# A two-layer decoder on eight cores: the tail of the first layer in another order, ternary weights by halves, one Hadamard level as matmuls, and the experts' input turned before it is normalised

## The chip, the cores and the metric

The kernel runs on the 8 cores of one Trainium2 chip. Each core takes one half of the tokens of one of the four batches of 256 tokens; in the first layer the two cores of a batch both compute all 256 tokens, since the second layer's attention needs them as keys. There are no messages between cores. The time is that of the slowest core in device microseconds. A core has a matmul engine (PE, with its weight loads as PEld), a vector engine (DVE), an activation engine (ACT), a general engine (POOL) and a queue that issues transfers (SP). Each runs its own list of instructions in order, and they wait for each other on semaphores that the code names.

## The reference, cut to what matters

```python
x = _layernorm(x + _L0_attn_ref(x, ...))                 # 32 heads of 8, causal with decay, then a sigmoid gate
x = _layernorm(x + _L0_xattn_ref(ctx_512, x, ...))       # "mixing": x is an adjacency; + gamma * sparse top-76 graph
x = _layernorm(x + _L0_ffn_ref(x, w_gate, w_up, w_down)) # ternary weights, Hadamard-rotated 8-bit activations
x = _layernorm(x + _L1_attn_ref(x, ...))
x = _layernorm(x + _L1_xattn_ref(x, ctx_512, ctx_512))
x = _layernorm(x + _L1_ffn_ref(x, router, gate_up, down))# 8 experts, the best 2 of each token

def h_bitlinear(x, w):
    xq = act_quant(fwht(x))      # Hadamard transform of the row, then round(x * 127 / max|x|)
    wq = weight_quant(w)         # scale = mean|w|;  clip(round(w / scale), -1, 1) * scale
    return jnp.einsum('bsh,oh->bso', xq, wq)
h_bitlinear(jax.nn.silu(h_bitlinear(x, w_gate)) * h_bitlinear(x, w_up), w_down)   # 256 -> 1024 -> 256
```

## The kernel before

The first layer handles two tiles of 128 tokens, called a = 0 and 1. All of it is written out by hand: the order of the calls at the foot of each engine's block is the order of that engine's queue, and nothing else decides it.

**Mixing.** `attended(a)` (DVE) applies the attention gate and takes the statistics of a tile's norm, `norm_root` (POOL) makes 1/sqrt(var), `graph(a)` (PE) adds the sparse graph to its transpose, `with_graph(a)` (DVE, L905) joins both and `graph_stats(a)` takes the next statistics. `root_and_guard(a)` (POOL, L808 to L811) makes the next root and a lower bound for the quantiser.

**FFN, in.** Tile a is transposed (`turn_tokens`), copied (`tokens`, ACT), rotated by a Hadamard matrix on PE (`rotate`), and `quantise(a)` (DVE, L926 to L931) finds the largest entry of each token and rounds into R1. R1 is transposed and copied as bf16; `gate_up(a)` (L520) multiplies by the ternary weights TGT and TUT; `gate` (ACT, L671) and `product` (DVE, L937) make the hidden row of 1024.

**Ternary weights.** For each of the three matrices ACT sums |w| (`absolute`), PE sums over partitions, DVE scales (`scale`), ACT takes a sign (`not_under`, 128x2048) and DVE compares and takes the minimum (`ternary`, L919, 128x2048). The last reads two tensors of SBUF.

**FFN, hidden.** The transform of 1024 columns is three levels of sums and differences over blocks of 128 columns (DVE `total_of` L745, `difference` L740 on DVE and POOL, the last level L961 on DVE and L842 on POOL), then eight transposes (`turn_hidden`, L533), copies (`hidden`, ACT), and eight matmuls with a 128x128 Hadamard matrix (`rotate_hidden`, L540; each float32 matmul shows as two records). `quantise_hidden(a)` (L966 to L970) finds the maximum of 1024 columns and the scale, `rounded_hidden` rounds, and eight transposes (L552), copies and `down(a)` (L562) follow. `residual(a)` (L989) reads its result, and the norms of both tiles end the layer at a barrier.

**Second layer.** Causal attention, then cross attention, then the experts. There DVE adds the residual (L1574), takes statistics, POOL makes the root, DVE normalises into XE (L164), PE transposes XE (L1451), ACT copies it to XT, and PE computes the router's logits (L1457) and all eight experts' products (L1462).

**Warm matmuls.** `keep_clock(n)` issues n matmuls of zeros whose result nobody reads.

Of the kernel before, what the change touches and what calls it, by code (L numbers as in the profile page):

```python
# [16 lines left out]
P = 128  # L17
B, S, D = 4, 256, 256
# [227 lines left out]
def layer0(M):  # L246
# [5 lines left out]
    HJ = FJ // 2  # L252
    with ExitStack() as local:
# [3 lines left out]
        def each(name, shape, dt=F32):  # L257
# [49 lines left out]
         scale_sb, tern_gate, tern_up, tern_d, a_done, aT, signs, mixed, guard, am1, scaled) = sems(M, *(  # L307
# [3 lines left out]
             "scale_sb tern_gate tern_up tern_d a_done aT signs mixed guard am1 scaled").split())  # L311
# [9 lines left out]
        def xbank(a):  # L321
            return bank(M, 6 + a)

# [26 lines left out]
        def _(pe):  # L350
# [103 lines left out]
            weigh(1)  # L454
            score_pair(6)
            weigh(2)
            weigh(3)
            score_pair(8)
            weigh(4)
            weigh(5)  # L460
            turn_sums(0)
            score_pair(10)
            weigh(6)
            turn_back(0)
            weigh(7)
            weigh(8)
            weigh(9)
            pe.wait_ge(ld_gate, 16)
            by_token("g", 1, 0, g_ps)
            pe.wait_ge(ld_o, 32)  # L470
            mix(0)
            weigh(10)
            pe.wait_ge(summed_act, 1)
            pe.wait_ge(summed_dve, 1)
            nc.tensor.matmul(bank(M, 2)[:, 0:2], ONE[:, :], SUMS[:, 0:2], start=True, stop=True).then_inc(total, 1)
            weigh(11)

            def graph(i):

                if i:  # L480
                    pe.wait_ge(g_sb, 1)
                nc.tensor.matmul(bank(M, i)[:, 0:S], M.IDF, SIG[:, i, :], start=True, stop=False)
                for j in range(TPS):
                    last = nc.tensor.matmul(bank(M, i)[:, j * P:(j + 1) * P], SIG[:, j, i * P:(i + 1) * P], M.IDF,
                                            start=False, stop=j == TPS - 1)
                last.then_inc(aT, 1)

            def keep_clock(n):

                for _ in range(n):  # L490
                    nc.tensor.matmul(bank(M, 5), M.WARM[:, 0:P], M.WARM[:, :], start=True, stop=True)
# [20 lines left out]
            def gate_up(a):  # L512
                pe.wait_ge(q1T, a + 1)
                for half in range(2):
                    if a:
                        pe.wait_ge(hg, half + 1)
                    for k, w in enumerate((M.TGT, M.TUT)):
                        pe.wait_ge(tern_up if k else tern_gate, 1)
                        for c in range(CH):
                            last = nc.tensor.matmul(bank(M, 2 * k + half), Q1T[a][:, c, :], w[:, c, half * HF:(half + 1) * HF],  # L520
                                                    start=c == 0, stop=c == CH - 1)
                        last.then_inc(gu, 1)

            def turn_hidden(a):
                pe.wait_ge(added, 5 * (a + 1))
                pe.wait_ge(subbed, 3 * (a + 1))
                pe.wait_ge(subbed_pool, 3 * (a + 1))
                if a:
                    pe.wait_ge(hg, 4)
                for half in range(2):  # L530
                    for j in range(HJ):
                        at = (half * HJ + j) * P
                        last = nc.tensor.transpose(hbank(a, half)[:, j * P:(j + 1) * P], HB_[a][:, at:at + P], M.IDF)  # L533
                    last.then_inc(hT, 1)

            def rotate_hidden(a):
                for half in range(2):
                    pe.wait_ge(hT_sb, 2 * a + half + 1)
                    for j in range(HJ):
                        last = nc.tensor.matmul(hbank(a, half)[:, j * P:(j + 1) * P], HT[a][:, half * HJ + j, :], M.HAD[:, P:2 * P],  # L540
# [14 lines left out]
            def down(a):  # L555
                pe.wait_ge(tern_d, 1)
                for j in range(FJ):
                    if j == HJ and a:
# [6 lines left out]
            pe.wait_ge(a_done, TPS)  # L565
            graph(0)
# [7 lines left out]
            mix(1)  # L574
            graph(1)
            keep_clock(5)
            turn_rounded(0)
            turn_tokens(1)
            keep_clock(2)
            rotate(1)  # L580
            pe.wait_ge(mixed, TPS)
            keep_clock(4)
            gate_up(0)
            turn_rounded(1)
            keep_clock(2)
            gate_up(1)
            keep_clock(6)
            pe.wait_ge(summed_act, 2)
            nc.tensor.matmul(xbank(0)[:, 0:1], ONE[:, :], SUMS[:, 2:3], start=True, stop=True).then_inc(total, 1)
            turn_hidden(0)  # L590
            rotate_hidden(0)
            turn_hidden(1)
            rotate_hidden(1)
            turn_hidden_rounded(0)
            turn_hidden_rounded(1)
# [4 lines left out]
        def _(act):  # L600
# [52 lines left out]
            def not_under(k):  # L653

                act.wait_ge(scale_sb, 2 if k == 2 else 1)
                nc.scalar.activation(OVER[k][:, :], RAW[k][:, :], ACT.Sign, bias=HALVES[:, k:k + 1]).then_inc(signs, 1)
# [10 lines left out]
            def gate(a):  # L667
                act.wait_ge(scaled, 2 * a + 1)
                for half in range(2):
                    act.wait_ge(gu, 4 * a + 2 * half + 1)  # L670
                    nc.scalar.activation(T[a][:, half * HF:(half + 1) * HF], bank(M, half), ACT.Silu,  # L671
                                         scale=SC[a][:, 4:5]).then_inc(tanhd, 1)
# [29 lines left out]
            affine(0)  # L702
            gates(0)
            exponentials(10)
            exponentials(11)
            act.wait_ge(weighed, len(STEPS))
# [964 lines left out]
```

## Time and profile before

| | |
|---|---|
| runs before | 149.8 and 150.96 us, median 150.38 us |
| profiled execution | 149.0 us; span of its slowest core, core 5, 147.3 us |
| spans of the eight cores | 145.2 to 147.3 us |
| busy on core 5 | PE 115.0 (78%), PEld 73.2 (50%), DVE 91.7 (62%), ACT 67.7 (46%), POOL 44.1 us (30%) |
| end of mixing and FFN (from the first graph product to the last norm of the layer) | about 31.7 to 73.0 us on core 5 |
| experts (from the end of cross attention) | about 125 to 145 us |

The spans of engines overlap, so the busy shares say little of the bound: in the FFN the vector engine is busy nearly throughout, in the experts the matmul engine is. The granted clock of PE in the profile is 1.0 (2.4 GHz) or 0.5 (1.2 GHz); a number between is a stretch with some of both.

### The profile page before, as it was taken

Reading aid. Unit: us, or ns where it says so; the run is one execution under the profiler, and the core shown is the slowest. Engines: PE = TensorE matmul, PEld = TensorE weight load, DVE = VectorE, ACT = ScalarE, POOL = GpSimd, SP = SyncE. Lnnn points to the kernel's source line nnn. Section 1 sums busy time; section 2 is a strip of 40 time slices with the busy share of each in tenths; the row PEclk is TensorE's granted clock in tenths of the full one; section 3 lists DMA queues with packets and bytes.
Section 4 is the critical chain, followed back from the end, with each engine's and each line's share of the span. In section 5 each row is a group of like instructions: output and inputs, shape, how many; then the busy total and the mean of one; then the engine's idle time right before and its main releaser. Section 6 shows DMA issues by size and latency. Waiting matters only on the chain. (4 is left out here: it accounts for less than half of the span.)

```text
span 147.3 us, 2562 instructions; the slowest of 8 cores (145.2 to 147.3 us)
## 1 busy us (share of the span) xinstructions
PE 115.0 (78%) x974; PEld 73.2 (50%) x974; DVE 91.7 (62%) x237; ACT 67.7 (46%) x109; POOL 44.1 (30%) x82
## 2 busy tenths in 40 slices
PE   6999979984957949929199979850789977999960
PEld 2654435763732439818199537630655433354650
DVE  0039998959775999993543494346797651535631
ACT  3078899677846407655013204450336675012310
POOL 6056896026678564200592000002000000200002
PEclk9999999999999995986757999999569999999999
DMA  3998999898000000000000000000000000000001
GB/s 117 219 324 286 330 319 305 274 345 311 16 7 2 0 0 0 0 0 0 0 4 0 0 2 4 0 0 0 4 0 0 0 4 0 0 0 0 4 0 36
DMA packets 3180, 10.74 MB, mean 73 GB/s; under 512 B 608, under 2 KB 1120, under 8 KB 2528
## 3 DMA queue, kind: packets, MB, share of 16 engines
q1 hardware_dynamic: 3168, 10.57, 22.6%
q8 instruction: 8, 0.13, 0.3%
q14 instruction: 4, 0.03, 0.1%
HBM read 10.44 MB, written 0.13 MB: 72 GB/s over the span
## 5 line engine op out<-in xcount | busy, mean ns | idle before, releaser
L157 POOL TENSOR_SCALAR RS<-AG 128x1 f32<-128x1 f32 x7 | 1.7, 238 | 81.1 <-DVE AG L147 81.1
L634 ACT ACTIVATE PR<-PS,NEAR 128x1024 f32<-128x1024 f32 x12 | 12.8, 1120 | 0.8 <-PE PS L396 0.8
L1545 DVE TENSOR_REDUCE x_NM<-PS 128x4 f32<-128x1024 f32 x8 | 9.7, 1223 | 2.7 <-PE PS L1377 2.7
L1495 ACT ACTIVATE x_PR<-PS 128x512 f32<-128x512 f32 x16 | 8.6, 597 | 2.3 <-PE PS L1390 2.0
L788 POOL TENSOR_SCALAR_AFFINE_SELECT PR<-PR 128x1024 f32<-128x1024 f32 x8 | 8.6, 1095 | 0.7 <-ACT PR L634 0.6
L1368 PE MATMUL PS<-IDB,QS 128*128 128x128 bf16 x32 | 4.0, 272 | 5.1 <-DVE QS L178 5.1
L396 PE MATMUL PS<-QM,QK 32*128 32x512 f32 x48 | 6.8, 639 | 1.3 <-ACT PR L634 1.3
L416 PE MATMUL PS<-PR,VM 128*32 128x128 f32 x192 | 6.7, 276 | 0.7 <-ACT PR L634 0.6
L1462 PE MATMUL PS<-GU,x_XT 128*128 128x512 f32 x16 | 7.1, 597 | 0.0
L1210 ACT ACTIVATE c_PR<-PS 128x768 f32<-128x768 f32 x4 | 3.0, 809 | 8.7 <-PE PS L1136 8.7
L416 PEld LDWEIGHTS PS<-PR,VM 128*32 128x32 f32 x192 | 4.8, 109 | 4.3 <-issue 1.7
L1377 PE MATMUL PS<-KX,x_Q 128*128 128x256 bf16 x32 | 6.6, 346 | 0.3 <-ACT x_Q L1487 0.3
L883 DVE MAX8 M<-TK 128x8 f32<-128x256 f32 x18 | 6.7, 411 | 0.0
L1390 PE MATMUL PS<-x_Q,KX 128*128 128x512 bf16 x16 | 5.1, 383 | 1.8 <-ACT x_Q L1503 0.7
L887 DVE MATCH_REPLACE8 TK<-M,TK 128x256 f32<-128x256 f32 x16 | 6.4, 407 | 0.0
L1368 PEld LDWEIGHTS PS<-IDB,QS 128*128 128x128 bf16 x32 | 3.2, 128 | 6.0 <-DVE QS L178 5.5
L854 DVE TENSOR_SCALAR QM<-QK,NEAR 128x512 f32<-128x512 f32 x2 | 1.3, 698 | 7.5 <-ACT QK L604 7.5
L540 PE MATMUL PS<-CST,PR 128*128 128x128 f32 x32 | 5.4, 340 | 0.3 <-ACT PR L677 0.2
L1271 DVE TENSOR_REDUCE c_NMX<-PS 128x4 f32<-128x1024 f32 x4 | 4.7, 1218 | 1.5 <-PE PS L1105 1.5
L540 PEld LDWEIGHTS PS<-CST,PR 128*128 128x128 f32 x32 | 5.1, 250 | 0.9 <-ACT PR L677 0.9
L354 PE MATMUL PS<-WARM 128*128 128x512 bf16 x10 | 4.4, 632 | 1.2 <-DVE WARM L850 1.2
L552 PE MATMUL PS<-NEAR,PR 128*128 128x128 f32 x16 | 3.1, 352 | 2.8 <-ACT PR L682 2.8
(266 smaller groups left out, 289.8 us busy)
## 6 DMA issues: line engine op xcount, KB each, us to landing
GU<-in_GU SPq DMA_DIRECT2D x1, 2048.0 KB, 16.5
RAW<-in_gate SPq DMA_DIRECT2D x1, 1024.0 KB, 10.2
RAW<-in_up SPq DMA_DIRECT2D x1, 1024.0 KB, 12.8
RAW<-in_down SPq DMA_DIRECT2D x1, 1024.0 KB, 15.7
DN<-in_DN SPq DMA_DIRECT2D x1, 1024.0 KB, 18.1
CST<-in_const SPq DMA_DIRECT2D x1, 645.0 KB, 17.7
FIRST<-in_first SPq DMA_DIRECT2D x1, 512.0 KB, 4.2
WQ<-in_WQ SPq DMA_DIRECT2D x1, 512.0 KB, 17.3
```

Source lines behind the costliest of these rows:

```text
L396: nc.tensor.matmul(bank(M, 2 * (s % 3) + g % 2), KT[rows, o, kt * P:(kt + 1) * P], QM[rows, :, o, qt * P:(qt + 1) * P], start=True, stop=T ...
L416: last = nc.tensor.matmul(bank(M, 6 + qt)[32 * i:32 * i + 32, chunk * P:(chunk + 1) * P], VM[:, kt, V_AT[m] + chunk, i, :], PR[:, s, g % 2 ...
L540: last = nc.tensor.matmul(hbank(a, half)[:, j * P:(j + 1) * P], HT[a][:, half * HJ + j, :], M.HAD[:, P:2 * P], start=True, stop=True)
L634: nc.scalar.activation(PR[:, s, :, :, :].rearrange("p g i q -> p (g i q)"), bank(M, 2 * (s % 3), 2), ACT.Exp, bias=bias, scale=0.125).then ...
L788: nc.gpsimd.affine_select(out=v, in_=v, compare_op=ALU.is_ge, fill=0.0, base=0, pattern=[[0, 2 * I0], [1, P]], channel_multiplier=-1).then ...
L883: done[i] = t.inc(nc.vector.max(M8[:, i, :], TK[:, i, :] if k else SIM[:, i, :]))
L887: done[i] = t.inc(nc.vector.match_replace(TK[:, i, :], M8[:, i, :], TK[:, i, :] if k else SIM[:, i, :], LOWEST))
L1368: last = nc.tensor.transpose(bank(M, at).bitcast(BF16)[:, g * P:(g + 1) * P], pair, M.IDB[:, :])
L1377: last = nc.tensor.matmul(out[:, (g % 2) * S:(g % 2 + 1) * S], Q1[:, j, g, :], KX[:, half, j, :], start=True, stop=True)
L1462: last = nc.tensor.matmul(bank(M, EXPERTS + b), XT[:, c, :], M.GU[:, b, c, :], start=c == 0, stop=c == CH - 1)
L1495: nc.scalar.activation(PR[n % 3][:, kt, :, :].rearrange("p g q -> p (g q)"), bank(M, score_bank(n) + kt), ACT.Exp, scale=DX ** -0.5).then_ ...
L1545: nc.vector.tensor_reduce(NM[:, n // 2 * 2 * GX + n % 2:(n // 2 + 1) * 2 * GX:2], bank(M, 2 * (n % 2), 2).rearrange("p (g k) -> p g k", g=GX),
```

## The change

No operand of the first layer's weights or tokens changes; the transfers are the same. The parts:

1. **Second half of attention.** `weigh(2)` goes ahead of `score_pair(6)`, `turn_sums(0)` ahead of `weigh(4)`, the first gate product, the product of the weight sums and `mix(0)` move up, the DVE sum over one weight matrix goes from round 6 to round 7 of the top-76 search, and `exponentials(10)` goes ahead of `gates(0)`.
2. **Ternary gate and up weights** are made in halves of 512 hidden columns. The first half of TUT is made between `attended(0)` and `with_graph(0)`, the halves of TGT after `graph_stats(0)` and after `attended(1)`, the second half of TUT after `graph_stats(1)`. `gate_up(a, half)` waits for its halves; that of tile 0, half 0 moves ahead of `turn_tokens(1)`. The down weights are made in halves of rows, one after each `quantise_hidden`.
3. **The guard** (two POOL instructions) becomes one DVE instruction in `quantise`, which waits for the root.
4. **Hadamard levels.** Tile 0 has two levels on DVE and POOL. The third is done by PE: `rotate_hidden_sums` makes sixteen matmuls in place of eight, in pairs that accumulate +H and +H or -H. `product(1, 0)` and `product(1, 1)` come right after the second level of tile 0.
5. **`quantise_hidden`** reduces the two halves apart, each as soon as it is there, with two more one-column instructions.
6. **Experts.** PE turns Y itself (matmul with the identity), and adds the mean as two matmuls of the broadcast mean with minus the identity; the factor 1/sqrt(var) goes into ACT's scales and the final weight. XE is made on POOL, for the residual alone. Warm matmuls there: 6 in place of 14. The FFN's warm matmuls are dealt out anew (21 in place of 19).

```diff
             def turn_hidden(a):
...
+            def rotate_hidden_sums():
+                pe.wait_ge(hT_sb, 2)
+                for half, sign in ((0, P), (1, 3 * P)):
+                    for j in range(HJ):
+                        out = hbank(0, half)[:, j * P:(j + 1) * P]
+                        nc.tensor.matmul(out, HT[0][:, j, :], M.HAD[:, P:2 * P], start=True, stop=False)
+                        last = nc.tensor.matmul(out, HT[0][:, HJ + j, :], M.HAD[:, sign:sign + P], start=False, stop=True)
+                    last.then_inc(h2, 1)
...
+            def ternary(k, half, out, n, done):
+                dve.wait_ge(scale_sb, 1)
+                dve.wait_ge(signs, n)
+                nc.vector.scalar_tensor_tensor(out[:, :, half * HF:(half + 1) * HF], columns(RAW[k][:, :], half), HALVES[:, k:k + 1],
+                                               columns(OVER[k], half), ALU.is_gt, ALU.min).then_inc(done, 1)
...
             def quantise(a):
+                dve.wait_ge(M.rooted, 2 * a + 2)
+                link(dve, t, nc.vector.tensor_scalar(GUARD[:, a:a + 1], VAR[:, a:a + 1], M.RS[:, a:a + 1], EPS / 127, ALU.mult, ALU.mult))
...
+            keep_clock(6)
+            pe.wait_ge(o_sb, 2)
+            for c in range(CH):
+                nc.tensor.matmul(bank(M, TURNED)[:, c * P:(c + 1) * P], Y[:, 0, c * P:(c + 1) * P], M.IDF, start=not c, stop=False)
+            pe.wait_ge(two, 2)
+            pe.wait_ge(M.stats, NORMS_BEFORE + 2)
+            mean = M.AG[:, 0, 0:1].broadcast_to([P, P])
+            for c in range(CH):
+                last = nc.tensor.matmul(bank(M, TURNED)[:, c * P:(c + 1) * P], mean, NEG_ID[:, :], start=False, stop=c == CH - 1)
```

**DVE, from the second tile's mixing to its quantiser, before.** Y is the tile's row, RS the root, AG the statistics, TUT and TGT the ternary weights, f_SC the quantiser's scales, f_R the rounded row, PR the hidden rows.

```order
L147 BN_AGGR AG<-ST 128x2 [waits dve_links_2]
L905 SCALAR_TENSOR_TENSOR Y<-Y,RS,PS 128x256 [waits aT_4,rooted_3]
L144 BN_STATS ST<-Y 128x6 [waits mixed_4]
L147 BN_AGGR AG<-ST 128x2 [waits dve_links_2]
L919 SCALAR_TENSOR_TENSOR TUT<-RAW,HALVES,QM 128x2048 [waits signs_4,scale_sb_4]
L926 TENSOR_REDUCE f_SC<-PS 128x1 [waits yh_5]
L928 TENSOR_SCALAR f_SC<-f_SC,GUARD 128x1 [waits guard_4,dve_links_2]
```

And the same stretch now:

```order
L147 BN_AGGR AG<-ST 128x2 [waits dve_links_2]
L964 SCALAR_TENSOR_TENSOR TGT<-RAW,HALVES,QM 128x2x512 [waits signs_4,scale_sb_4]
L950 SCALAR_TENSOR_TENSOR Y<-Y,RS,PS 128x256 [waits aT_4,rooted_3]
L144 BN_STATS ST<-Y 128x6 [waits mixed_4]
L147 BN_AGGR AG<-ST 128x2 [waits dve_links_2]
L964 SCALAR_TENSOR_TENSOR TUT<-RAW,HALVES,QM 128x2x512 [waits signs_4,scale_sb_4]
L990 TENSOR_TENSOR PR<-PR,PS 128x512 [waits gu_5,tanhd_5]
L978 TENSOR_SCALAR GUARD<-VAR,RS 128x1 [waits rooted_3]
```

A half of a ternary matrix now stands between the statistics and the instruction that uses their root, the one behind the second statistics is half as long, and tile 0's first product has come ahead of tile 1's quantiser.

**DVE, after the first products of the hidden rows, before.** The rows with f_SC are `quantise_hidden`.

```order
L937 TENSOR_TENSOR PR<-PR,PS 128x512 [waits gu_5,tanhd_5]
L745 TENSOR_TENSOR PR<-PR 128x512 [waits subbed_pool_5,subbed_5,added_5]
L961 TENSOR_TENSOR PR<-PR 128x256
L745 TENSOR_TENSOR PR<-PR 128x256 [waits hg_5]
L937 TENSOR_TENSOR PR<-PR,PS 128x512 [waits gu_5,tanhd_5]
```

And now:

```order
L776 TENSOR_TENSOR PR<-PR 128x2x128 [waits subbed_5]
L990 TENSOR_TENSOR PR<-PR,PS 128x512 [waits gu_5,tanhd_5] x2
L781 TENSOR_TENSOR PR<-PR 128x256 [waits hg_5] x2
L776 TENSOR_TENSOR PR<-PR 128x256 [waits hg_5]
L781 TENSOR_TENSOR PR<-PR 128x2x128 [waits subbed_pool_5,added_5]
```

The last level of tile 0 (L745 of 512 and L961 of 256 columns) is gone from DVE, and both products of tile 1 follow at once.

**PE, ahead of the experts, before.** x_XE is the normalised row, WARM the zeros.

```order
L1440 MATMUL PS<-NEAR,x_CN 128x128 x2
L1446 MATMUL PS<-WARM 128x512 x14
L1451 MATMUL PS<-NEAR,x_XE 128x128 [waits x_done_7]
L1451 MATMUL PS<-NEAR,x_XE 128x128
L1446 MATMUL PS<-WARM 128x512 x2
```

And now:

```order
L1516 MATMUL PS<-NEAR,x_CN 128x128 x2
L1522 MATMUL PS<-WARM 128x512 x6
L1528 MATMUL PS<-NEAR,x_Y 128x128 [waits o_sb_7]
L1528 MATMUL PS<-NEAR,x_Y 128x128
L1533 MATMUL PS<-x_NEG_ID,AG 128x128 [waits stats_3,two_7]
L1533 MATMUL PS<-x_NEG_ID,AG 128x128
L1522 MATMUL PS<-WARM 128x512 x2
```

PE no longer waits for XE (x_done) but for the row and, one step later, for its statistics.

## Rows read from the trace of the kernel before

**Rows 1.** Cores: us from first to last instruction, mean granted clock of PE.

```profile
core 5: 147.3 us, clock 0.930
core 6: 145.2 us, clock 0.953
```

**Rows 2.** Timeline, core 5, DVE, 33 to 48 us: start us, us, engine, line, operation.

```profile
33.00 0.48 DVE L905 SCALAR_TENSOR_TENSOR Y<-Y,RS,PS 128x256 f32<-128x256 f32 x1 [1.48 <-PE PS L484]
...
34.87 2.34 DVE L919 SCALAR_TENSOR_TENSOR TGT<-RAW,HALVES,QM 128x2048 bf16<-128x2048 f32 x1
...
41.74 0.48 DVE L905 SCALAR_TENSOR_TENSOR Y<-Y,RS,PS 128x256 f32<-128x256 f32 x1 [0.99 <-POOL RS L158]
...
42.82 2.34 DVE L919 SCALAR_TENSOR_TENSOR TUT<-RAW,HALVES,QM 128x2048 bf16<-128x2048 f32 x1
...
46.93 0.21 DVE L928 TENSOR_SCALAR f_SC<-f_SC,GUARD 128x1 f32<-128x1 f32 x1 [1.44 <-POOL GUARD L811]
...
47.38 0.54 DVE L931 TENSOR_SCALAR f_R<-PS,f_SC,CST 128x256 f32<-128x256 f32 x1
```

**Rows 3.** Timeline, core 5, POOL, 34 to 46 us: roots and guards.

```profile
34.26 0.29 POOL L808 TENSOR_SCALAR VAR<-AG,GAM 128x1 f32<-128x1 f32 x1 [2.14 <-DVE AG L147]
...
35.17 2.45 POOL L810 TENSOR_TENSOR GUARD<-VAR,HALF 128x1 f32<-128x1 f32 x1
...
43.00 2.33 POOL L808 TENSOR_SCALAR VAR<-AG,GAM 128x1 f32<-128x1 f32 x1 [0.64 <-DVE AG L147]
```

**Rows 4.** Timeline, core 5, DVE, 47 to 70 us: hidden rows to the residual.

```profile
47.84 0.68 DVE L937 TENSOR_TENSOR PR<-PR,PS 128x512 f32<-128x512 f32 x1
...
52.43 0.88 DVE L745 TENSOR_TENSOR PR<-PR 128x512 f32<-128x512 f32 x1
53.23 0.94 DVE L961 TENSOR_TENSOR PR<-PR 128x256 f32<-128x256 f32 x1
...
59.01 1.22 DVE L966 TENSOR_REDUCE f_SC<-PS 128x1 f32<-128x1024 f32 x1 [0.33 <-PE PS L540]
...
60.85 2.34 DVE L919 SCALAR_TENSOR_TENSOR TDT<-RAW,HALVES,QK 128x2048 bf16<-128x2048 f32 x1
...
64.81 0.21 DVE L970 TENSOR_SCALAR f_SC<-f_SC 128x1 f32<-128x1 f32 x1
...
69.22 0.48 DVE L989 SCALAR_TENSOR_TENSOR PR<-PS,f_SC,X 128x256 f32<-128x256 f32 x1 [0.57 <-PE PS L562]
```

**Rows 5.** Timeline, core 7, DVE: the second scale and the first residual.

```profile
64.46 0.21 DVE L970 TENSOR_SCALAR f_SC<-f_SC 128x1 f32<-128x1 f32 x1
67.55 0.48 DVE L989 SCALAR_TENSOR_TENSOR PR<-PS,f_SC,X 128x256 f32<-128x256 f32 x1
```

**Rows 6.** Timeline, core 5, PE: the Hadamard matmuls of tile 0, of tile 1.

```profile
55.58 3.40 PE L540 MATMUL PS<-CST,PR 128*128 128x128 f32 x16
...
60.09 2.05 PE L540 MATMUL PS<-CST,PR 128*128 128x128 f32 x16 [0.24 <-ACT PR L677]
```

**Rows 7.** Windows, core 5: stretch, length, busy us of PE, PEld, DVE, ACT, POOL, PE clock, DMA.

```profile
52.20:54.30 2.10, 0.03 (x2) 0.06 (x1) 2.10 (x4) 0.00 (x0) 1.69 (x2) 1.00 0.00 0
...
55.60:57.00 1.40, 1.40 (x6) 1.40 (x7) 1.40 (x5) 1.40 (x2) 0.00 (x0) 0.50 0.00 0
...
128.00:130.00 2.00, 1.41 (x7) 0.42 (x5) 0.41 (x1) 0.37 (x1) 0.57 (x1) 1.00 0.00 0
```

**Rows 8.** Chain that ended last, core 5: start us, us, what (AG is the statistics).

```profile
127.49 0.19 DVE AG L147
...
128.67 0.42 DVE x_XE L164
...
129.14 0.44 PE PS L1451 x2
...
130.65 6.97 PE PS L1462 x16
```

More of the change, by code:

```diff
@@ L252, in layer0 @@
     HJ = FJ // 2
+    GRAPH = (0, 4)
     with ExitStack() as local:
@@ L322, in xbank, with columns @@
             return bank(M, 6 + a)
+        def columns(w, half):
+            return w.rearrange("p (c f) -> p c f", c=CH)[:, :, half * HF:(half + 1) * HF]
         def hbank(a, half):
@@ L510, in turn_rounded, with gate_up @@
                 last.then_inc(r1T, 1)
-            def gate_up(a):
+            def gate_up(a, half):
                 pe.wait_ge(q1T, a + 1)
[L514 to L522, printed above, removed]
+                pe.wait_ge(tern_gate, half + 1)
+                pe.wait_ge(tern_up, half + 1)
+                if a:
+                    pe.wait_ge(hg, half + 1)
+                for k, w in enumerate((M.TGT, M.TUT)):
+                    for c in range(CH):
+                        last = nc.tensor.matmul(bank(M, 2 * k + half), Q1T[a][:, c, :], w[:, c, half * HF:(half + 1) * HF],
+                                                start=c == 0, stop=c == CH - 1)
+                    last.then_inc(gu, 1)
             def turn_hidden(a):
-                pe.wait_ge(added, 5 * (a + 1))
-                pe.wait_ge(subbed, 3 * (a + 1))
-                pe.wait_ge(subbed_pool, 3 * (a + 1))
                 if a:
+                    pe.wait_ge(added, 9)
+                    pe.wait_ge(subbed, 5)
+                    pe.wait_ge(subbed_pool, 5)
                     pe.wait_ge(hg, 4)
+                else:
+                    pe.wait_ge(added, 4)
+                    pe.wait_ge(subbed, 2)
+                    pe.wait_ge(subbed_pool, 2)
+                src = HB_[1] if a else HA_[0]
                 for half in range(2):
@@ L665, in quantised, with gate @@
                                      bias=-MAGIC).then_inc(q1T, 1)
-            def gate(a):
+            def gate(a, half):
                 act.wait_ge(scaled, 2 * a + 1)
[L669 to L672, printed above, removed]
+                act.wait_ge(gu, 4 * a + 2 * half + 1)
+                nc.scalar.activation(T[a][:, half * HF:(half + 1) * HF], bank(M, half), ACT.Silu,
+                                     scale=SC[a][:, 4:5]).then_inc(tanhd, 1)
             def hidden(a):
@@ L950, in second_level, with second_sum @@
+            def second_sum(a, half, n):
+                dve.wait_ge(added, n)
+                if half:
+                    dve.wait_ge(subbed, SUBBED * a + 1)
                 else:
-                    dve.wait_ge(subbed_pool, 3 * a + 1)
+                    dve.wait_ge(subbed_pool, SUBBED_POOL * a + 1)
                 total_of(HB_[a], HA_[a], half * HF, HF, 1).then_inc(added, 1)
-                if half:
-                    difference(nc.vector, HB_[a], HA_[a], HF, HF, 1).then_inc(subbed, 1)
```

256 lines of the change are left out of this document (151 added, 105 removed).

## The prediction

> **What bounds the kernel now.** I read the spans of the cores first. Core 5 sets the time at 147.3 us, core 6 has 145.2 [rows 1]: up to 2 us of the time is a matter of which core has its matmul clock low. The profiled execution took 149.0 us, 1.7 more than the span, and the median of the runs is 150.38, 1.4 above that execution. I work out a difference in the trace and take it off the median.
>
> Then I read the vector engine's timeline through the FFN. From the first hidden product at 47.84 to the second tile's scale at 64.81 it has one wait, 0.33 us [rows 4]. That stretch is bound by DVE. Ahead of it the pace is set by a hand-over: DVE takes statistics, POOL makes the root, DVE goes on. There the reader should see the 1.44 us that DVE waited for the guard [rows 2]. On POOL, the same kind of one-column instruction took 0.29 us alone, but 2.33 us beside the ternary of 42.82 to 45.16, and the guard's power took 2.45 beside the one of 34.87 [rows 2, 3]. A ternary holds up POOL for as long as it lasts.
>
> Ahead of the experts one chain sets the time: statistics, root, XE, transposes, copy, router, products [rows 8].
>
> **The second half of attention.** DVE stops waiting about 0.6 us there, but `attended(0)` waits for `mix(0)`, which I put at most 0.2 us earlier. The first TUT half (half of 2.34, with its fixed part 1.2 us [rows 2]) then stands in front of `with_graph(0)` and holds up the root: I have it at 32.9, before 33.00 [rows 2]. Worth 0 to -0.2; I take 0. The moved signs, `absolute(2)` and the matmul of the sums lie in ACT's and PE's waits; if that cover goes, each tenth of a microsecond that ACT's first sign is late is a tenth for the whole first tile.
>
> **Roots, halves and guard.** In place of the full TGT, a half stands ahead of `quantise(0)`. It ends near 35.9, POOL needs 0.8 more for its two instructions, the quantiser with its new guard instruction 1.7: R1 is ready at 38.4, before near 39.3, so -0.9. Then a TGT half stands behind `attended(1)`, and the root that started at once before is held up by +1.1. So `with_graph(1)` starts at 41.9, before 41.74 [rows 2]. Its statistics end at 43.05, the TUT half at 44.2, POOL's first instruction at 44.35, the root at 45.0. The guard's two POOL instructions are gone, and 1.7 us of quantiser follow: R1 ready at 46.7, before 47.38 + 0.54 = 47.92 [rows 2]. **Term 1: -1.2.** It lies between -2.3 (halves hold nothing up) and 0 (all that halving gains is lost at the root again); the rows of POOL's held-up instructions are nearest, so I take the value with the holds in it.
>
> **DVE from there to the second scale** (before 47.92 to 65.02):
> - Tile 0's first product stands ahead of the quantiser now, in DVE's wait for the root: 0.7 us of 47.84 [rows 4]. **Term 2: -0.7.**
> - The last level of tile 0 goes: 52.43 to 54.17 less overlap, 1.7 us [rows 4]. **Term 3: -1.7.**
> - The wait of 0.33 before the maximum [rows 4] goes, since PE has both halves ready. **Term 4: -0.3.**
> - Half of the down ternary stands ahead of the second scale, not 2.34 us [rows 4]. **Term 5: -1.1.**
> - Each maximum of 1.22 us becomes two of about 0.7, with two more one-column instructions of 0.21 [rows 4]: +0.5 for each tile. **Term 6: +1.0.**
> - More differences run on DVE and POOL side by side: between 0 and 0.5, since L961 took 0.94 us for 256 columns beside POOL where an L745 of 512 took 0.88 [rows 4]. **Term 7: +0.2**, as only some of them meet.
>
> Sum of terms 2 to 7: -2.6. The second scale comes at about 61.2 on core 5, before 65.02.
>
> **The cover of the sixteen matmuls.** PE has tile 0's second level at 49.7, ends its transposes at 51.3, has the copies at 52.0, and needs 3.9 us for 32 records at the pace of 60.09 (0.12 each) [rows 6], until 55.9. DVE, busy with tile 1, comes for the first half at 55.0 and for the second at about 56.3. So the added eight matmuls cost nothing, with 0.4 us in hand. They cost what exceeds that once the clock is low, as at 55.58, where 16 records took 3.40 [rows 6].
>
> **Behind the second scale** core 7 needed 67.55 - 64.46 = 3.1 us to the first residual, core 5 4.4 [rows 4, 5], with the low clock. The second down half (1.2) is new on DVE there, but lies in the wait for the transposes of ACT's and DVE's rounded halves; at worst it delays the second tile by 0.4, inside the time in which the first tile's down products run. **Term 8: 0** for a core at full clock. I don't count core 5's 1.3 us of low clock as gained, since some other core can have it.
>
> **Experts.** Before, from the end of the statistics (127.68) to PE's first transpose took 1.46 us, and the transposes 0.44 [rows 8]. Now Y is turned while DVE takes the statistics, and after them PE adds the mean in four records; with the drain I put 0.7 from the statistics to ACT's copy, where before it was 1.9. The 0.58 us root, the scale and XE lie beside the copy and the router; XE on POOL (about 1.3 us) must be there only at the end, and the weight's extra 0.2 us before the last product ends, where DVE waits anyway. The mean matmuls have no row: between 0.44 (the transposes' own [rows 8]) and twice that. **Term 9: -1.2** (-1.5 to -0.8).
>
> Sum: -1.2 - 2.6 - 1.2 = -5.0. Against the profiled execution that is 144.0; against the median **145.4 us**.
>
> **Rivals.**
> - *Quicker.* POOL is not held up, or core 5's low clock goes with the idle 2.1 us of 52.20 [rows 7]. In the first case, signs that come a little late let POOL start ahead of the half, and the roots come 1.1 us earlier at one place or two; in the second 1.3 us more. Either gives about 6.8: 143.6 us. For it: the signs of the first half end within a tenth of a microsecond of the statistics by my times. Against: DVE had its next instruction started 0.2 us before POOL (42.82 against 43.00 [rows 2, 3]). Chance 0.16. The Trainium skill ("SBUF — State Buffer", section "SBUF: two separate sides") has the shared pair of ports go to whichever of DVE and GpSimd starts first, for its whole instruction, when DVE reads two inputs from SBUF; the order at those places, not the length, would then decide, as the 2.33 us beside 0.29 bear out.
> - *Part of it lost.* One of the many hand-overs has no slack: the signs late for the TUT half, or tile 1's differences waiting for POOL. About 1.6 less: 147.0 us. For it: POOL's share in tile 1 grows by waits that I could place only to 0.3 us. Chance 0.13.
> - *Half clock under the sixteen matmuls.* At 3.40 / 16 = 0.21 us a record 32 records take 6.8, 2.9 more, of which 0.4 is covered, and tile 1's matmuls queue behind: the gain shrinks by 2.8 to 2.2, 148.2 us. For it: the clock was at 0.50 at exactly this place on core 5 [rows 7]. Against: it fell after a stretch in which PE was idle 2.1 us [rows 7], which the earlier transposes and products of tile 1 now fill. Chance 0.13.
> - *Slower: the experts' products at half clock.* Sixteen records of 0.436 take 6.97 us at full clock [rows 8]. With eight warm matmuls less, PE may come to them at 1.2 GHz: twice the time is +7.0, net +2.0, 152.4 us. It decides from 12 of the 16 records on (12 x 0.436 = 5.2, all that the rest gains). Against: the removed matmuls ran while PE would wait anyway, and the new chain is 1.2 us shorter, so PE still works about 2.6 of 3.1 us there (six warm matmuls 1.3, two turns 0.4 each, two warm ones 0.4); before, it was busy 1.41 of 2.00 us and kept 1.00 [rows 7]. Chance 0.06. The Trainium skill ("TensorE: Matmul & The Clock Gate", "Part 1: The HAM clock gate") makes the gate follow how busy the array was lately; it would give this case only if those few idle tenths of a microsecond counted.
>
> **How the numbers follow.** The forecast's own case, 144.2 to 146.8, has 0.52. A measurement of this kernel tells 2% from no change, 147.4 us and 153.4 us. Faster by over 2%: 0.52 + 0.16 + 0.08 of the third case = 0.76. Within 2%: 0.05 + 0.13 = 0.18. Slower: 0.06. The range from 143.2 to 148.4 takes in the quicker case and the half clock under the sixteen matmuls, and leaves out the slow case and the tails.
>
> **What would show it.** In the changed kernel's timeline: POOL's first root instruction behind each ternary half at about 1.2 us, not 0.25 (term 1); `with_graph(1)` near 41.9 and the second R1 near 46.7; no wait of DVE over 0.3 us from there to the second scale near 61.2 (terms 2 to 6); the first maximum without a wait for PE (cover); the first residual near 64.3; PE at clock 1.00 from the router to the last down product, with 1.2 us less from the statistics to the experts' first product (term 9). The prediction is wrong if DVE waits for the sixteen matmuls, if the roots come later than 45.0, or if the experts' sixteen records take over 8 us.

## The result and the profile after

The changed kernel takes 144.0 us (median of 11 runs, 143.3 to 144.3) where the kernel before takes 149.6 beside it. The ratio is 0.9653, with a 95% interval of 0.962 to 0.9686: 5.2 us less. The forecast was 145.4 us, and 5.0 less.

Spans of the cores in the profiled execution after; its own time was 143.94 us.

```profile
core 4: 142.2 us, clock 0.944
core 5: 137.1 us, clock 0.975
```

The spread has grown: 137.1 to 142.2, where it was 145.2 to 147.3 [rows 1]. One number for the slowest core mixes the change with luck on that core. So I cut every core's span at the same instructions and took means over the eight cores. The start is the first instruction of QM on DVE (at 8.73 us on core 4 after), the first residual is L1056 (L989 before), XO the output of causal attention, x_Y the experts' input ahead of its norm.

```
us, mean of 8 cores      before   after   difference
start of QM                8.28    7.87   -0.41
  to the first residual   59.53   56.15   -3.38
  to c_XT (next layer)     5.19    4.92   -0.27
  to XO                   26.47   25.71   -0.76
  to x_Y                  25.92   25.75   -0.17
  to the first GU product  3.94    2.86   -1.08
  to the end              16.77   16.72   -0.05
```

The differences add up to 6.1 us, more than the 5.2 of the time: 0.41 of it is the start, which varies from core to core, and a mean takes in cores that do not set the time. Two stretches are what the change is about, and two more (-0.27, -0.76) got shorter though nothing in them was changed. Timeline of core 4 after, tile 1's way from its mixing to its quantiser, POOL in the first fence and DVE in the second: start us, us, engine, line, operation.

```profile
40.14 1.20 POOL L157 TENSOR_SCALAR RS<-AG 128x1 f32<-128x1 f32 x1 [1.28 <-DVE AG L147]
43.28 1.24 POOL L845 TENSOR_SCALAR VAR<-AG,GAM 128x1 f32<-128x1 f32 x1 [1.30 <-DVE AG L147]
```

```profile
39.96 1.28 DVE L964 SCALAR_TENSOR_TENSOR TGT<-RAW,HALVES,QM 128x1024 bf16<-128x1024 f32 x1
42.02 0.48 DVE L950 SCALAR_TENSOR_TENSOR Y<-Y,RS,PS 128x256 f32<-128x256 f32 x1 [0.78 <-POOL RS L158]
...
44.28 0.68 DVE L990 TENSOR_TENSOR PR<-PR,PS 128x512 f32<-128x512 f32 x1
45.19 0.21 DVE L978 TENSOR_SCALAR GUARD<-VAR,RS 128x1 f32<-128x1 f32 x1 [0.23 <-POOL RS L846]
...
46.34 0.54 DVE L984 TENSOR_SCALAR f_R<-PS,f_SC,CST 128x256 f32<-128x256 f32 x1
```

The wait of 1.44 us for the guard [rows 2] is now 0.23, and the first product lies in what was that wait. POOL's one-column instructions still last as long as a ternary half: 1.20 beside the one of 39.96, 1.24 beside the TUT half of 43.09. Further on, core 4, DVE up to the first residual:

```profile
55.41 0.68 DVE L1029 TENSOR_REDUCE f_SC<-PS 128x1 f32<-128x512 f32 x1
56.56 0.69 DVE L1034 TENSOR_REDUCE f_SC<-PS 128x1 f32<-128x512 f32 x1
57.93 1.27 DVE L971 SCALAR_TENSOR_TENSOR TDT<-RAW,HALVES,QK 128x1024 bf16<-128x1024 f32 x1
61.52 0.21 DVE L1037 TENSOR_SCALAR f_SC<-f_SC 128x1 f32<-128x1 f32 x1
62.49 1.28 DVE L971 SCALAR_TENSOR_TENSOR TDT<-RAW,HALVES,QK 128x1024 bf16<-128x1024 f32 x1
64.79 0.48 DVE L1056 SCALAR_TENSOR_TENSOR PR<-PS,f_SC,X 128x256 f32<-128x256 f32 x1
```

No row here has a wait in brackets: DVE is busy from 45.4 to the residual. Windows of PE, core 4 after (stretch, length, busy us, granted clock, DMA share, GB/s):

```profile
52.00:56.00 4.00, 3.78 (x33) 1.00 0.01 2
66.00:69.00 3.00, 0.15 (x1) 0.89 0.00 0
69.00:75.00 6.00, 6.00 (x25) 0.50 0.02 4
99.00:106.00 7.00, 6.09 (x36) 0.51 0.01 2
```

The sixteen doubled matmuls ran at 2.4 GHz. At the start of the next layer six microseconds ran at 1.2 GHz, and the low clock came back at 99. Ahead of the first fall PE was idle 3.23 us (its timeline on core 4):

```profile
68.85 0.45 PE L1145 MATMUL PS<-NEAR,X 128*128 128x128 f32 x1 [3.23 <-PEq L254]
```

Core 4 before has both falls too, about 2.5 us later: 0.54 in 72 to 78 us and 0.55 in 102 to 109.

The chain ahead of the experts, core 4 after (start us, us, what):

```profile
122.63 0.44 DVE x_Y L1663
123.11 0.71 PE PS L1528 x4
123.88 0.68 PE PS L1533 x4
124.56 0.43 PE PS L1522 x2
125.03 0.61 PE PS L1539 x4
125.64 6.97 PE PS L1544 x16
```

Statistics and root are gone from the chain of [rows 8]. Two groups of four records stand in their place, 0.71 us for turning Y and 0.68 for the mean; the sixteen records of the experts take 6.97 us as before.

### The profile page after: what moved, and what is told of

Its sections match the earlier page's. It is cut to its first block and busy times, and to the rows that moved or that the text cites. A ratio compares the mean times of both kernels' runs of the same rounds, so it can differ in the third digit from the quotient of the medians.

```text
span 142.2 us, 2617 instructions; the slowest of 8 cores (137.1 to 142.2 us)
## 1 busy us (share of the span) xinstructions
PE 113.2 (80%) x984; PEld 72.1 (51%) x990; DVE 91.7 (65%) x246; ACT 68.1 (48%) x111; POOL 43.2 (30%) x81
## 5 line engine op out<-in xcount | busy, mean ns | idle before, releaser
L157 POOL TENSOR_SCALAR RS<-AG 128x1 f32<-128x1 f32 x7 | 3.7, 527 | 75.6 <-DVE AG L147 75.6
L1466 PE MATMUL PS<-x_Q,KX 128*128 128x512 bf16 x13 | 4.3, 382 | 2.6 <-ACT x_PR L1577 1.1
L495 PE MATMUL PS<-WARM 128*128 128x512 bf16 x19 | 5.4, 379 | 0.1
L359 PE MATMUL PS<-WARM 128*128 128x512 bf16 x10 | 4.4, 631 | 1.2 <-DVE WARM L896 1.2
L1569 ACT COPY x_Q<-PS 128x512 bf16<-128x512 bf16 x4 | 2.2, 587 | 6.4 <-PE PS L1444 6.4
L1475 PE MATMUL PS<-x_PR,VX 128*32 128x128 f32 x128 | 5.2, 279 | 0.1
```

The lines of the kernel that those rows point to most:

```text
L1466: nc.tensor.matmul(bank(M, score_bank(n) + kt), KX[:, half, j, kt * P:(kt + 1) * P], Q2[:, j, :, :].rearrange("p g q -> p (g q)"), start=T ...
L1475: last = nc.tensor.matmul(bank(M, 6)[32 * g:32 * g + 32, chunk * P:(chunk + 1) * P], VX[:, kt, n, :], p[:, kt, g, :], start=m == 0 and not kt,
```

## Experiments

All ratios below are against runs of the kernel before on the same chip. The stretches of the table agree to 0.05 us between most cores, unless their clocks differ, so the cuts tell more than the totals, which the slowest core sets. The changed kernel's first residual comes 56.04 to 56.15 us after the start of QM on six of its eight cores; "56.1" is meant so.

**Tile 0's last level back on DVE (term 3).**

```diff
-            rotate_hidden_sums()
+            rotate_hidden(0)
...
+            last_difference(0)
...
             product(1, 0)
+            last_sum(0)
+            last_difference(0)
             product(1, 1)
```

> The changed kernel with tile 0's last Hadamard level back on DVE and POOL, behind the first product of tile 1, and eight matmuls in place of sixteen. Theory (DVE sets the pace from the second R1 to the second scale): the second scale comes 1.5 to 1.7 us later after the second R1 than the 15.2 us of the changed kernel, and the time is about 1.6 us above it (ratio to the kernel before 0.976). Rival (the sixteen matmuls on PE had become nearly as long as DVE's work): without them PE gives back a part, the time is only 0.8 us or less above the changed kernel (0.970).

First residual 57.57, so +1.47 to +1.50 on every core that starts the stretch alike. PE waits for DVE again (core 4 of this kernel):

```profile
50.96 1.06 PE L538 MATMUL PS<-NEAR,PR 128*128 128x128 f32 x8 [1.75 <-DVE PR L1014]
```

The ratio, 0.964 [0.9593, 0.9687], does not show it; the mean of the cores' spans over the runs does (141.6 against 140.4 us), and the slowest core differs by 0.4. The price on the path holds: from the second R1 to the second scale it is 1.5 us. Of this two thirds did not reach the time of these runs; the stretches beyond the layer's end differ between cores by more than that.

This kernel showed something that I had not asked of it. PE and its windows, core 3:

```profile
53.10 3.37 PE L555 MATMUL PS<-CST,PR 128*128 128x128 f32 x16
```

```profile
55.00:60.00 5.00, 4.76 (x32) 0.80 0.00 0
```

The sixteen records took 3.37 us instead of the 2.05 of [rows 6]: with the level back on DVE, PE idles 1.90 us ahead of them on this core, and three of its eight cores fell below 1.00 between 45 and 64.5 us. So did three of the kernel before (0, 3 and 5). Of the eleven kernels here that have the level on PE, the changed one among them, none did, on any of their 88 cores. Here the low clock lay in DVE's shadow and cost nothing: the first residual of cores 3 and 7 comes at 57.59 and 57.57, as on the others. In the kernel before, cores 0, 3 and 5 need 0.3 to 0.4 us more from the second R1 to the second scale.

**Experts' part as before (term 9).** All of the second layer's end is the old code.

> The changed kernel with the experts' part of the kernel before (normalised XE turned, 14 warm matmuls). Theory (term 9): from the end of the statistics to the first expert product 2.8 us again in place of 1.8, everything behind it alike, the time 1.1 us above the changed kernel (ratio 0.973). Rival (the turned, unnormalised row gives its gain back in the ACT scales and the final weight): under 0.5 us above it (0.968).

x_Y to the first product 3.93 or 3.94 on all cores, 2.86 with the change: 1.08 us, nothing else moved. Ratio 0.9686 [0.9643, 0.9729].

**Tile 0's statistics ahead of attention's last normalisation.**

```diff
             with_graph(0)
+            graph_stats(0)
             normalise(1)
-            graph_stats(0)
             ternary(0, 0, M.TGT, 2, tern_gate)
```

> The changed kernel with one swap on DVE: graph_stats(0) ahead of normalise(1), as in the kernel before, so that 0.85 us of DVE work with one operand in SBUF stand between tile 0's second statistics and the ternary half. Theory (a ternary half holds POOL up for its whole length, an instruction with one SBUF operand does not): POOL's first instruction of that root falls from 1.24 to about 0.3 us, the first R1 comes 0.7 us earlier, the time falls by 0.7 (ratio 0.960). Rival (POOL is slow there for a reason of its own, or mix(1) and the first rotation, which now come 0.65 later, end last): POOL's instruction stays near 1.2 us, or the first R1 does not move; the time as in the changed kernel (0.965).

First residual 55.4 (-0.7), ratio 0.9556 [0.9506, 0.9607]. POOL and then the ternary half on core 2 of this kernel, last POOL on core 4 of the changed one:

```profile
33.73 0.29 POOL L845 TENSOR_SCALAR VAR<-AG,GAM 128x1 f32<-128x1 f32 x1 [1.30 <-DVE AG L147]
34.11 0.56 POOL L846 TENSOR_TENSOR RS<-VAR,MHALF 128x1 f32<-128x1 f32 x1
```

```profile
34.34 1.28 DVE L964 SCALAR_TENSOR_TENSOR TGT<-RAW,HALVES,QM 128x1024 bf16<-128x1024 f32 x1
```

```profile
34.97 1.24 POOL L845 TENSOR_SCALAR VAR<-AG,GAM 128x1 f32<-128x1 f32 x1 [1.99 <-DVE AG L147]
```

The same instruction takes 0.29 us when three short DVE instructions (0.35 and, for two, 0.49 us) stand between the statistics and the ternary half, and 1.24 when the half comes at once. POOL's second instruction (34.11) had started before the half (34.34) and took 0.56 us, as long as without a half beside it. The Trainium skill ("SBUF — State Buffer", section "SBUF: two separate sides") has DVE and GpSimd share one pair of ports; the trace agrees with that in this pair of rows, since only the order was changed.

**Tile 1's maximum in one instruction (half of term 6).**

```diff
-            quantise_hidden(1)
+            quantise_whole(1)
```

`quantise_whole` has one reduce over both banks, 1024 columns.

> The changed kernel with tile 1's maximum over 1024 columns in one instruction again, tile 0's in two halves. Theory (DVE sets the pace; splitting a maximum whose two halves are both there costs 0.5 us, term 6): from first to second scale 3.2 us in place of 3.7, the time 0.5 us below the changed kernel (ratio 0.962). Rival (the split pays by its earlier start for tile 1 too, since PE's second half is not ready when DVE comes): no gain or a loss (0.965 or more).

First residual 55.52 (-0.56), ratio 0.9568 [0.9526, 0.9611]. The reduce of 1024 columns took 1.23 us where the two of 512 took 0.68 and 0.69, and two one-column instructions of 0.16 and 0.27 with their gaps go.

**No warm matmuls ahead of the experts.**

```diff
-            keep_clock(6)
```

> The changed kernel without the six warm matmuls ahead of the experts. Theory (the clock is kept by the work around it, the warm matmuls are not needed): granted clock 1.00 in the experts' sixteen product records, 12.05 us from the first of them to the last residual as before, time unchanged (0.965). Rival (the slower case of the prediction: PE comes to the products at half clock once the filling is thin): the records of the products take up to 13.9 in place of 7.0 us, the time up to 7 us more (up to 1.01).

x_Y to the first product 3.62 to 3.82 where it was 2.86, in the mean 0.85 us for six warm matmuls. My expectation, that they were not needed, was wrong. PE on core 6 of this kernel, the turn of Y and the mean, then its window:

```profile
121.14 1.22 PE L1527 MATMUL PS<-NEAR,x_Y 128*128 128x128 f32 x4 [1.52 <-DVE x_Y L1662]
122.16 1.06 PE L1532 MATMUL PS<-x_NEG_ID,AG 128*128 128x128 f32 x4
```

```profile
120.00:124.00 4.00, 2.86 (x12) 0.62 0.00 0
126.00:130.00 4.00, 4.00 (x11) 0.99 0.00 0
```

The small matmuls ran at 1.2 GHz, and the experts' products had 2.4 GHz again. So the slow rival (16 records at half the clock, +7) was far off: with no warm matmul ahead of the turns (the two behind them stay), turns and mean cost 0.85 more and the products started at 2.4 GHz on all eight cores. On two cores, 6 and 7, the way to x_ACC was 1.3 to 1.5 longer, for what the last section tells of other kernels too. Ratio 0.9683 [0.9618, 0.9748].

**Warm matmuls over the layer's end.**

```diff
             down(1)
+            keep_clock(11)
```

> The changed kernel with eleven warm matmuls (2.4 us) behind the last down product, in the 3.2 us in which PE waits for the norm and the barrier at the end of the first layer. Theory (the cores' spans differ by where PE's clock falls after that wait, from 24.0 us without it to 26.5 us with it from the first causal copy to the attention's output): all cores then have about 24.0 to 25, and the time of the slowest falls by 1.5 us (ratio 0.955). Rival 1 (the clock falls there for another reason than PE's idleness): the stretch stays at 25.6 to 26.5 us, the time unchanged (0.965). Rival 2 (the fall is only put off to the next wait of PE, ahead of cross attention, where it costs as much): the causal stretch falls by 2 us, the one behind it grows, the time within 0.5 us.

Core 3 of this kernel, windows of PE:

```profile
66.00:69.00 3.00, 2.14 (x12) 1.00 0.00 0
69.00:75.00 6.00, 5.94 (x44) 1.00 0.02 4
```

PE's idle time at the layer's end shrank from 3.23 to 0.86 us, and the clock stayed. Residual to c_XT is 4.72 or 4.73 and c_XT to XO 23.98 or 23.99 on all eight cores, where the changed kernel had 4.72 to 5.19 and 23.97 to 26.55. Ratio 0.9415 [0.936, 0.947]. The medians, 144.0 and 141.0, are 3.0 us apart for one line; the ratios say 3.6, and each is known to 0.5 to 0.8 us.

**The same, and over the two waits around cross attention's start** (twelve warm matmuls behind causal attention's last product, seven ahead of cross attention's transposes).

> As the last, and also twelve warm matmuls behind the causal attention's last product and seven ahead of the first transposes of cross attention, in PE's wait of 5.2 us there. Theory: the clock stays at 1.00 in cross attention's first 8 us too (0.50 in the changed kernel); that stretch, 25.3 to 26.1 us, is partly bound by DVE's maxima, so it gives 1 to 1.5 us more; time 2.5 to 3 us below the changed kernel (ratio 0.947). Rival (cross attention's first part is bound by DVE whatever PE's clock): no more than the run before gives (0.955).

XO to x_Y 24.71 or 24.72 on every core (25.35 to 26.11 in the changed kernel, 25.48 to 26.10 with the layer end's warm matmuls alone), ratio 0.9333 [0.9264, 0.9403].

**Both TGT halves together (the hold in term 1).**

```diff
             ternary(0, 0, M.TGT, 2, tern_gate)
+            ternary(0, 1, M.TGT, 3, tern_gate)
             quantise(0)
             attended(1)
-            ternary(0, 1, M.TGT, 3, tern_gate)
```

> The changed kernel with both halves of TGT's ternary ahead of quantise(0), as the whole one stood before, instead of one there and one behind attended(1). Theory (term 1's account of POOL being held up for as long as a half lasts): POOL's first root instruction for tile 1's mixing, 1.20 us behind the half in the changed kernel, takes about 0.25, the first tile's quantiser comes 0.7 later (POOL's power is held up by the second half), and the two nearly cancel on DVE up to the root: with_graph(1) starts 0.8 earlier relative to the first instruction of QM, the second R1 too, and the first residual comes at 55.3 instead of 56.1. Ratio about 0.960. Rival 1 (the halves are an even trade): residual within 0.2 of 56.1. Rival 2 (the first tile's gate products come too late for DVE's first product, so that halving was needed): a wait of DVE over 0.5 us before L990 (first product) and a residual at 56.5 or later, ratio 0.968 or more.

The mechanism is as expected; POOL's instruction behind `attended(1)`, core 2 of this kernel:

```profile
39.68 0.24 POOL L157 TENSOR_SCALAR RS<-AG 128x1 f32<-128x1 f32 x1 [1.28 <-DVE AG L147]
```

But the first residual is 55.93, only 0.15 earlier: the first rival's number, not the theory's 55.3. From `with_graph(0)` to the first tile's quantiser DVE needs 4.69 us, in the changed kernel 3.87, and from there to `with_graph(1)` 4.17 where it was 5.13. That is +0.82 and -0.96. My expectation named both parts and then set only the second against the residual. Where the second half of TGT stands is an even trade.

**Both down halves behind the second scale (terms 5 and 8).**

```diff
-            down_ternary(0)
...
             rounded_hidden(1)
+            down_ternary(0)
             down_ternary(1)
```

> The changed kernel with both halves of the down ternary behind the second scale. Theory (DVE's sum bounds the stretch up to the first residual, so where the half stands does not matter): second scale 1.27 earlier (terms' own step 5 in full), but the first residual within 0.2 us of 56.1, because the down products wait for the second half; ratio 0.965. Rival (as the prediction has it, the path leads through the second scale and ACT's rounding, and what stands behind it is covered): first residual 1.0 to 1.3 earlier, ratio 0.956.

Second scale 0.75 earlier, first residual 56.52, 0.4 later; ratio 0.965 [0.9606, 0.9694]. Neither expectation is met: the scale did not gain the half's whole 1.27, because PE is not ready for DVE there (core 2 of this kernel):

```profile
57.61 0.69 DVE L1029 TENSOR_REDUCE f_SC<-PS 128x1 f32<-128x512 f32 x1 [0.34 <-PE PS L559]
```

The half fills a wait of 0.34 us and the rest stands on DVE's path wherever it is put. At the residual, one half ahead of the second scale is worth 0.4 us against both behind it. What the whole matrix ahead of the scale would cost, as in the kernel before, no run of its own shows.

**PE later at the sixteen matmuls (the cover).**

```diff
-            keep_clock(4)
+            keep_clock(10)
             pe.wait_ge(mixed, TPS)
             turn_hidden(0)
```

> The changed kernel with ten instead of four warm matmuls ahead of the first tile's turn, so that PE comes to tile 0's transposes and the sixteen doubled matmuls 1.3 us later. It measures the cover that the prediction put at 0.4 us. Theory (cover about 0.5: second half ready near 56.06 on core 4 and wanted at 56.56): DVE waits about 0.8 us before the second half's maximum, tile 1's maximum too comes no later than DVE by itself, and the first residual comes 0.8 later, 56.9; ratio about 0.970. Rival (cover of 1.3 or more): residual within 0.1 of 56.1. Rival 2 (no cover at all, DVE had been pacing on PE): residual 1.3 later, 57.4.

First residual 56.95 (+0.85), ratio 0.969 [0.9623, 0.9757]. DVE on core 2 of this kernel:

```profile
57.19 0.69 DVE L1034 TENSOR_REDUCE f_SC<-PS 128x1 f32<-128x512 f32 x1 [0.72 <-PE PS L552]
```

PE was put off by six times 0.215 us, 1.29. DVE came 0.18 late to the first half's maximum and waited 0.72 for the second; at the residual that is 0.85. So the matmuls were covered with about 0.4 us in hand. Six warm matmuls right ahead of the sixteen gave no result: they write a bank that ACT still reads, and nothing in the code orders the two.

**The kernel before with the eleven warm matmuls of the layer's end.**

> The kernel before with eleven warm matmuls behind the down products, nothing else. It tells whether the clock's fall at the layer's end was there before the change and what it cost. Theory (same idle wait, same fall): first residual unchanged at 59.4, residual to causal copy 4.7 instead of 5.2, causal copy to XO 24.0 instead of 26.2 to 26.8 on every core, so 3.0 us less on the typical core; ratio 0.980. Rival (the fall belongs to the changed kernel's shorter way there): no difference, ratio 1.00.

c_XT to XO is 23.97 or 23.98 on all cores, where it was 26.2 to 26.8: the fall of the clock and its price were there before the change. Ratio 0.9842 [0.9784, 0.9901]. It is not the full 3.0 us, as four cores of this execution (2, 3, 5 and 6) had a later first residual (60.2 to 61.7, the other four 59.3 to 59.5). PE on core 2, a window of it there, and the same window on core 4:

```profile
54.38 1.07 PE L533 MATMUL PS<-NEAR,PR 128*128 128x128 f32 x8 [2.07 <-DVE PR L962]
55.69 3.34 PE L540 MATMUL PS<-CST,PR 128*128 128x128 f32 x16 [0.24 <-ACT PR L678]
```

```profile
56.00:60.00 4.00, 4.00 (x23) 0.57 0.00 0
```

```profile
56.00:60.00 4.00, 2.75 (x24) 1.00 0.00 0
```

It is what core 5 showed in [rows 6, 7]: after an idle 2.07 us the sixteen records take 3.34. This alone is cheap: the four cores that had it (1, 2, 5, 6) need 17.5 to 17.7 us from the second R1 to what follows the second scale, the others 17.25. The larger part comes behind the second scale. There five cores were at the low clock (0, 2, 3, 5, 6) and took 3.5 to 4.4 us to the first residual, the other three 3.1; core 0 made it up by an early second R1. In the four microseconds ahead of these windows PE was busy 1.69 us on both cores; one lost the clock and one kept it.

**All that gained by itself, together** (statistics ahead, tile 1's maximum whole, the warm matmuls of both kinds).

> The changed kernel with the four edits that gained by themselves: tile 0's statistics ahead of normalise(1) (first residual 0.7 earlier alone), tile 1's maximum in one instruction over both banks (0.56 earlier alone), eleven warm matmuls behind the down products, twelve behind causal's last product and seven ahead of cross attention's transposes. Theory: all four add up, as the first two shorten DVE's path at different places and the others only hold the clock: first residual at 54.8 on the typical core, then 4.7, 24.0, 24.7, 2.86, 12.05 and 4.7 on every core, 1.26 less than with the warm matmuls alone; ratio 0.925, about 138.5 us. Rival (the two DVE edits come off the critical path together, since PE's or ACT's part for tile 1 is then the last): first residual 55.2 or later, ratio 0.929 or more.

138.5 us, ratio 0.9268 [0.9211, 0.9325]; first residual 54.82. The slowest core took 136.7 us, the quickest 135.7. All stretches have the expected length (4.73, 23.99, 24.71, 2.86, 12.05), the cores lie within 1.0 us of each other, and what they still differ in is the start of QM (7.84 to 8.90). This kernel beats both.

## Why the prediction came out as it did

The gain came as forecast in sign and size: the profiled execution took 143.94 us where the sum gave 144.0. The median of 144.0 lies 0.2 below the likeliest case's own span of 144.2 to 146.8, which was reckoned from a base that was too high. The closeness is in part luck, as the terms show. Step by step, from the start of QM:

- **Attention, 0.** `with_graph(0)` at 24.30 before on seven cores, and at 24.29 to 24.37 after on six. Right.
- **Term 1, -1.2.** Roots held for 1.20 to 1.24 us by each half, as forecast. Core 5: `with_graph(1)` 33.04 before, 33.28 after (forecast +0.16), second R1 38.68 before, 37.61 after: -1.07. The other seven cores had R1 at 38.8 to 39.4 before and gained 0.8 to 1.8.
- **Terms 2 to 7, -2.6.** From R1 to the first instruction behind the second scale core 5 went from 17.68 to 15.42, -2.26; five other cores had 17.25 or 17.26 and gained 1.8. This sum was too large, by three terms. Term 3 was 1.5 and not 1.7. Term 4, the wait of 0.33 before the maximum, belongs to the low clock of [rows 7]: cores 0 and 3, with the same fall, wait 0.22 and 0.21, and core 7 before comes to it without a wait:

```profile
58.68 1.21 DVE L966 TENSOR_REDUCE f_SC<-PS 128x1 f32<-128x1024 f32 x1
```

  Term 6 was too small: from the start of a maximum to what follows its scale DVE needed 1.83 and 1.94 us for the two tiles before (core 7) and needs 2.52 and 2.65 after (core 5), which makes 1.4 us and not 1.0. Undone for tile 1 it gave 0.56 of its 0.7 back, since DVE then waited about 0.1 for PE's second half. Term 5's 1.1 agrees with the rows: 2.26 us from the start of the ternary to the next maximum before, 1.19 after, with DVE busy throughout.
- **Cover of the sixteen matmuls, 0.4 in hand.** Measured about 0.4, at clock 1.00. Right.
- **Term 8, 0.** Missed by 0.18. Core 7 before needed 3.09 us from the last scale instruction to the residual [rows 5], core 4 after 3.27 (61.52 to 64.79). I let the second half (1.28) lie in the wait for the rounded transposes; on that core this wait was 0.85 us. The half fills it and runs over, and the first tile pays, not only the second.
- **Term 9, -1.2.** Measured 1.08. The mean took 0.68 us, inside the 0.44 to 0.88 that I gave it. The 2.6 us of work that the slower rival names there add up to 2.5, which changes nothing.
- **Not counted:** core 5's low clock. It had two low stretches in the FFN. The one of [rows 7], behind PE's idle 2.1 us, it shares with cores 0 and 3 of the same execution; it cost 0.3 to 0.4 us up to the second scale. The other lies behind the second scale, which core 5 alone had: 4.42 us to the residual where the other seven needed 3.08 or 3.09. PE on core 5 before, its window there, then the same transposes on core 4 after:

```profile
65.88 1.97 PE L552 MATMUL PS<-NEAR,PR 128*128 128x128 f32 x8 [2.76 <-ACT PR L682]
```

```profile
67.00:70.00 3.00, 3.00 (x20) 0.72 0.00 0
```

```profile
62.60 1.09 PE L571 MATMUL PS<-NEAR,PR 128*128 128x128 f32 x8 [1.21 <-ACT PR L715]
```

So the expensive fall stood behind a wait for the second scale, 2.76 us before and 1.21 after, and not behind the 2.1 us that the rival "quicker" named. With a wait of 2.5 to 2.8 us there one core of eight in the profile of before had it, and five of eight in that of the kernel before with eleven warm matmuls; with 0.5 to 1.5 us none did of the 96 cores of the changed kernel and its variants, the eight with term 3 undone among them. The wait is shorter since the ternary ahead of the scale is halved and four warm matmuls stand in it; no run takes either away by itself, so that this kept the clock is argued and not shown. The rival's outcome came true on the slowest core, by another wait than it gave. By its own terms it would be 5.0 + 1.3 = 6.3 and not the 6.8 that the prediction wrote for both its halves.

So the total of 5.0 was met with errors that offset each other. Slowest core against slowest core, the profiled executions differ by 5.1. Of this 4.46 lie in the FFN: the end of both low stretches gave 1.8 where the sum had 0.3 (term 4), and all else 2.7 where it had 3.5, as term 6 cost 0.4 more, term 8 0.2, and terms 3 and 1 gave 0.2 and 0.1 less. The experts gave 1.07, and 0.5 was given back where the clock fell at a less lucky moment. Why 144.0 and not 145.4: the two runs that I took off from had a median of 150.38, all ten runs of the kernel before 149.6. That is 0.8 of the 1.4; the rest is that the medians differ by 5.6.

I read [rows 7] at the FFN and the experts and did not look at the clock behind the layer's end, where all eight cores before and seven after lose 1.6 to 3.3 us. It bears on no term of the change, but it was the largest single thing to be had.

## What to carry to other kernels

Follow the granted clock across every barrier and hand-over between layers, also where nothing is changed: here a wait of PE of 3.2 us cost itself and on most cores a slow stretch behind it, and zeros multiplied into a free bank took that away. Where POOL makes a scalar that DVE waits for, put DVE's short or one-input instructions right behind the statistics and the two-input one after them. Half a long instruction is worth, where it stands, the wait that it fills and little more (0.34 us of wait, 0.4 at the residual). A wait read on one core can be that core's clock: look at a second core before it becomes a term. And between cores that draw different lots, compare stretches, not the slowest core.

## What the runs showed of the hardware

**After the same wait the clock falls on one core and not on another.** The idle time at the layer's end is 3.23 or 3.24 us on all cores of the changed kernel. Core 4 then had six microseconds at 0.50, core 5 none (c_XT to XO 26.55 and 23.97). Cores 0, 3 and 7 had a shorter low stretch and took 25.6:

```profile
67.00:75.00 8.00, 7.45 (x56) 1.00 0.01 3
```

That is core 5's PE in the changed kernel. The Trainium skill ("TensorE: Matmul & The Clock Gate", "Part 1: The HAM clock gate") lets the gate follow recent activity on a grid of its own that does not restart with the kernel; by that rule, equal idle times may end unequally, and the two cores agree.

**A third clock.** In three profiled executions two cores of a die (4 and 5, 6 and 7, 2 and 3) took 13.3 to 13.5 us from the first experts' product to x_ACC instead of 12.05. PE was not idle before it. Core 4 of the kernel with warm matmuls at the layer's end:

```profile
124.00:126.00 2.00, 2.00 (x6) 1.00 0.00 0
...
127.00:128.00 1.00, 1.00 (x4) 0.81 0.00 0
```

The granted clock stays at 0.81 until the last microsecond, neither 1.0 nor 0.5. It costs 1.3 to 1.5 us at the end of the program, and the kernel before with warm matmuls had it too. The Trainium skill ("TensorE: Matmul & The Clock Gate", "Part 1: The HAM clock gate") has a limit on peak current that takes a whole die to 13/16 of the clock, 0.8125, under dense matmuls on several of its cores. The value agrees with the rows; but in these three executions two cores of a die had it and the other two kept 1.00 in the products. What picks them is open.
